# Expert products of a mixture-of-experts stage in three rounded passes instead of one float32 product

## The chip, the cores and the metric

The kernel runs on one core of one Trainium2 chip. The metric is the device time of one execution in microseconds (us), the median over several runs. A profile comes from one further execution of its own.

## What is computed

The reference is a two-layer transformer over x of 2 x 1024 tokens by 256 features. Layer 0 is attention and then a mixture of experts, layer 1 is another attention and a dense gated network. The change concerns the experts of layer 0 alone:

```python
E, K, H, F_EXP = (64, 6, 256, 176)
def _swiglu(x, g, v, o):
    return jax.nn.silu(x @ g) * (x @ v) @ o
...
scores = jax.nn.softmax(x @ w_router.T, axis=-1)
topw, topi = jax.lax.top_k(scores, K)
...
def body(acc, ws):
    g, v, o, cw = ws
    return (acc + cw[:, None] * _swiglu(x, g, v, o), None)
```

Every token goes to 6 of 64 experts. Everything is float32.

## The kernel before, in words

The five engines have a program each: TensorE (PE), VectorE (DVE), ScalarE (ACT), GpSimd (POOL) and SyncE (SP, which issues most transfers). The order on each engine is written by hand; semaphores, counted up with `then_inc` and awaited with `wait_ge`, tie them together. An engine works through its program strictly in order.

The router gives every token its places in a table `slots` in memory, 256 rows for each of the 64 experts, and tokens beyond 256 go to overflow tiles that a later stage, `moe_overflow`, computes. `moe_experts` then takes the experts one after the other. It writes them in rounds of four (`QUAD`), since weights and rows have four buffers: `quad(0)`, a loop over the middle 14 rounds, and `quad(15)`. In names such as `down(g, b - 1)`, g is the round and b the expert in it; here e is the expert's number, 4g + b. For an expert e the steps are:

- SP `load`: the expert's 256 rows and its weights, five transfers; the gate and value weights lie side by side in `ex_wgv` (128 partitions x 2 x 368), the output weights in `ex_wo` (128 x 2 x 256).
- PE `turn`: four 128x128 transposes of the rows into `ex_x_ps` (PSUM, one buffer). DVE `copy_in` brings them to `rowsT` (SBUF, two buffers).
- PE `project`: six float32 matmuls with 256 moving columns into `ex_up_ps` (two buffers), by the helper `expert_up` (L1026).
- ACT `expert_gate`: two Silu activations (L1032, L1033). DVE `expert_hidden`: three multiplications of the gate in SBUF with the value in PSUM into `ex_hid` (L1038 to L1040).
- PE `down`: four float32 matmuls with 256 moving columns into `ex_y_ps` (one buffer), by `expert_down` (L1045, L1046). ACT `copy_out` to `ex_out` (L1504, two buffers), and SP `store` back to `slots` (L1417).

PE's order is project(e), turn(e+1), down(e-1). SP's is store(e), load(e+4). POOL has no arithmetic here; after half of the experts it issues the loads of four overflow tiles in one go (`load_over`).

The helper `three_passes` (L154) and subtractions on POOL (L2480), both used elsewhere in this kernel already, serve layer 1: an operand w is kept as a head, w rounded to the format fp32r that TensorE takes in one pass, and a remainder w - head, also fp32r, and a product is head x head + head x rest + rest x head:

```python
    for a_head, a_rest, b_head, b_rest in terms:
        for a, b in ((a_head, b_head), (a_head, b_rest), (a_rest, b_head)):
            i = pe.matmul(out, a, b, start=n == 0, stop=n == 3 * len(terms) - 1)
```

Of the kernel before, what the change touches and what calls it, by code (L numbers as in the profile page):

```python
# [1367 lines left out]
def moe_experts(nc, m, c, a, slots, wgv, wo, bufs, over_table, over_rows, over_first, over_loaded):  # L1368

    NG4 = NE // QUAD  # L1370
    with ExitStack() as ctx:
        l = Mem(nc, ctx)
        rows = l.sb("rows", [P, QUAD, 2, D])
        xT = l.sb("rowsT", [P, 2, DK, SLOTS])
        gate = l.sb("ex_gate", [P, 2, 2, SLOTS])
        hid = l.sb("ex_hid", [P, 2, 2, SLOTS])
        out = l.sb("ex_out", [P, 2, 2, D])
        up_ps = l.ps("ex_up_ps", [P, 2, 3, 512])
# [4 lines left out]
        stored = [m.sem(f"ex_stored{b}") for b in range(2)]  # L1383
        d = sems(m, "ex", "padded rows_cleared x_turned x_copied up_done gate_done hid_done y_done y_copied")
        region = slots[0:OVER0, :].rearrange("(e t p) d -> e p t d", p=P, t=2)
# [3 lines left out]

        def rounds(eng, quad, first=0):  # L1390

            quad(0)
            with eng.Fori(1, NG4 - 1) as g:
                quad(g)
            quad(NG4 - 1)
# [4 lines left out]
        def is_first(g):  # L1400
            return isinstance(g, int) and g == 0

        with nc.Block() as block:

            @block.sync
            def _(sp):
                def load(e, b):
                    sp.dma_start(rows[:, b], region[bass.ds(e, 1)].rearrange("o p t d -> p (o t) d")
                                 ).then_inc(r_loaded[b], 16)
                    load_expert(sp, wgv[:, b], wo[:, b], w_loaded[b],  # L1410
                                *(a[f"L0_ffn_w{n}"][bass.ds(e, 1)].rearrange("o r n -> (o r) n") for n in "gvo"))

                def quad(g):
                    for b in range(QUAD):
                        e = g * QUAD + b
                        sp.wait_ge(d["y_copied"], e + 1)
                        sp.dma_start(region[bass.ds(e, 1)].rearrange("o p t d -> p (o t) d"), out[:, b % 2]  # L1417
                                     ).then_inc(stored[b % 2], 16)
# [12 lines left out]
                quad(0)  # L1431
                with sp.Fori(1, NG4 - 1) as g:
                    quad(g)
                quad(NG4 - 1)
                for b in range(2):
                    sp.wait_ge(stored[b], 16 * NE // 2)

            @block.gpsimd
            def _(pool):
                pool.wait_ge(d["rows_cleared"], 1)  # L1440
                pool.wait_ge(d["y_copied"], NE // 2)
                for b in range(QUAD):
                    u = QUAD + b
                    load_over(pool, a, slots, over_table, b, over_rows[:, u], wgv[:, u], wo[:, u], over_first)

            @block.tensor
            def _(pe):
                def turn(g, b):

                    e = g * QUAD + b  # L1450
                    if b < QUAD:
                        pe.wait_ge(r_loaded[b], g * 16 + 16)
                    else:
                        pe.wait_ge(r_loaded[0], g * 16 + 32)
                    if not (is_first(g) and b == 0):
                        pe.wait_ge(d["x_copied"], e)
                    for k in range(DK):
# [5 lines left out]
                def project(g, b):  # L1463
                    e = g * QUAD + b
                    pe.wait_ge(w_loaded[b], g * LOADS + LOADS)
                    pe.wait_ge(d["x_copied"], e + 1)
                    if not (is_first(g) and b < 2):
                        pe.wait_ge(d["hid_done"], e - 1)
                    expert_up(pe, wgv[:, b], xT[:, b % 2], up(b % 2)).then_inc(d["up_done"], 1)

                def down(g, b):

                    e = g * QUAD + b
                    pe.wait_ge(d["hid_done"], e + 1)
                    if not (is_first(g) and b == 0):
                        pe.wait_ge(d["y_copied"], e)
                    for t in range(2):
                        i = expert_down(pe, hid[:, b % 2], wo[:, b % QUAD], y_ps[:, t, :], t)
# [11 lines left out]
                turn(0, 0)  # L1490
                rounds(pe, quad)
                down(NG4, -1)

            @block.scalar
            def _(act):
                def copy_out(g, b):
                    e = g * QUAD + b
                    act.wait_ge(d["y_done"], e + 1)
                    if not (is_first(g) and b < 2):
                        if b >= 0:  # L1500
                            act.wait_ge(stored[b % 2], g * 32 + b // 2 * 16)
                        else:
                            act.wait_ge(stored[1], g * 32 - 16)
# [12 lines left out]
                rounds(act, quad)  # L1516
                copy_out(NG4, -1)

            @block.vector
            def _(dve):  # L1520
                def copy_in(g, b):
                    e = g * QUAD + b
                    dve.wait_ge(d["x_turned"], e + 1)
                    if not (is_first(g) and b < 2):
                        dve.wait_ge(d["up_done"], e - 1)
                    dve.tensor_copy(xT[:, b % 2], x_ps[:, :, :]).then_inc(d["x_copied"], 1)  # L1526

                def quad(g):
                    for b in range(QUAD):
                        e = g * QUAD + b  # L1530
                        if not (is_last(g) and b == QUAD - 1):
                            copy_in(g, b + 1)
                        dve.wait_ge(d["gate_done"], e * 2 + 2)
                        if not (is_first(g) and b < 2):
                            dve.wait_ge(d["y_done"], e - 1)
                        expert_hidden(dve, up(b % 2), gate[:, b % 2], hid[:, b % 2]).then_inc(d["hid_done"], 1)

                dve.memset(wo[:, :, 1, :], 0.0).then_inc(d["rows_cleared"], 1)
# [3 lines left out]
                dve.wait_ge(d["padded"], 1)  # L1542
                copy_in(0, 0)
                rounds(dve, quad)

# [1387 lines left out]
```

## Time and profile before

| | |
|---|---|
| median of 3 runs | 2411.26 us (2410.01 to 2414.82) |
| the profiled execution | 2416.01 us, its span in the trace 2414.8 us |
| PE busy over the span | 2062.1 us (85%) |
| DVE, ACT, POOL busy | 1300.1, 1103.1, 689.5 us |
| granted TensorE clock, mean | 0.900 of full |
| stage of the experts in the trace | 902 to 1218 us |

The trace counts its times in us from the first instruction. Durations of one instruction include its way through the engine's pipeline, so two in a row can overlap in their records; the distance from start to start is what an engine can repeat.

### The profile page before, as it was taken

To read this page: it belongs to the slowest core of one execution; us is meant where nothing else is said; L and a number is where in the kernel's file an instruction comes from. 1 tells how busy PE (TensorE), PEld (TensorE's weight loads), DVE (VectorE), ACT (ScalarE), POOL (GpSimd) and SP (SyncE) were. 2 spreads that over 40 slices of the span, in tenths; PEclk is the share of its full clock that TensorE was granted. 3 is DMA by queue.
4 is the path that set the end of the run, shared out by engine and by line. 5 is a ranking of instruction groups with operands and counts; after the bars stand their busy time and mean duration, and the time that the engine had idled before them with its cause. 6 is when DMAs were issued, how large, how long until landed. Compare 5 with 4: busy or idle time off the path is not lost. (4 is left out here: it accounts for less than half of the span.)

```text
span 2414.8 us, 38131 instructions
## 1 busy us (share of the span) xinstructions
PE 2062.1 (85%) x10675; PEld 1330.9 (55%) x10740; DVE 1300.1 (54%) x2746; ACT 1103.1 (46%) x2238; POOL 689.5 (29%) x788
## 2 busy tenths in 40 slices
PE   4877999999860769999974999999789999997698
PEld 1442232332340438888862457777555677775587
DVE  4776888885036224343435766666435555553433
ACT  0672677777410102222211457777424677772322
POOL 0221000000102750020005247777500466661100
PEclk7895899999755589999986999999899899998899
DMA  7943000000102427787742101121100011112000
GB/s 214 289 70 53 2 0 0 0 1 1 40 2 72 165 96 217 224 261 222 225 133 70 35 19 50 43 52 43 43 0 0 10 32 25 30 31 70 0 18 18
DMA packets 186794, 173.73 MB, mean 72 GB/s; under 512 B 20707, under 2 KB 171605, under 8 KB 185686
## 3 DMA queue, kind: packets, MB, share of 16 engines
q1 hardware_dynamic: 174614, 143.23, 21.5%
q0 software_dynamic: 10720, 29.44, 3.8%
q8 instruction: 43, 0.70, 0.1%
q14 instruction: 41, 0.34, 0.0%
q10 hardware_dynamic: 1376, 0.02, 0.0%
HBM read 96.15 MB, written 61.60 MB: 65 GB/s over the span
## 5 line engine op out<-in xcount | busy, mean ns | idle before, releaser
L2480 POOL TENSOR_TENSOR w_rest<-work,w_head 128x512 fp32r<-128x512 f32 (+3 forms) x384 | 395.4, 1042 | 223.6 <-ACT w_head L2437 219.2
L769 DVE TENSOR_REDUCE half_max<-m_ps 128x1 f32<-128x512 f32 x512 | 316.5, 684 | 52.3 <-PE m_ps L694 51.8
L823 ACT ACTIVATE weights<-s_ps 128x512 f32<-128x512 f32 x512 | 266.0, 603 | 99.0 <-PE s_ps L709 99.0
L2326 DVE TENSOR_REDUCE piece_max<-m_ps 128x1 f32<-128x512 f32 (+3 forms) x384 | 201.2, 549 | 202.3 <-PE m_ps L2253 159.4
L2433 ACT ACTIVATE work<-s_ps 128x512 f32<-128x512 f32 (+3 forms) x384 | 187.6, 489 | 100.7 <-PE s_ps L2281 77.4
L2437 ACT ACTIVATE w_head<-work 128x512 fp32r<-128x512 f32 (+3 forms) x384 | 201.4, 524 | 57.0 <-PE o_ps L2290 46.7
L694 PE MATMUL m_ps<-kT,qT 96*128 (+1 forms) x512 | 210.8, 414 | 6.5 <-DVE half_max L769 4.5
L709 PE MATMUL s_ps<-qT,kT 99*128 (+1 forms) x512 | 190.3, 384 | 7.2 <-ACT weights L823 7.2
L2290 PE MATMUL o_ps<-w_head,lat_head 128*128 128x512 f32 (+3 forms) x384 | 184.3, 480 | 1.5 <-POOL w_rest L2480 1.3
L1026 PE MATMUL ex_up_ps<-rowsT,ex_wgv 128*128 128x256 f32 (+1 forms) x768 | 177.9, 382 | 4.3 <-DMA ex_wo<-in_L_ffn_wo_dram 3.5
L1026 PEld LDWEIGHTS ex_up_ps<-rowsT,ex_wgv 128*128 128x128 f32 (+1 forms) x768 | 143.3, 187 | 28.2 <-issue 2.2
L1526 DVE COPY rowsT<-ex_x_ps 128x512 f32<-128x512 f32 x64 | 44.3, 692 | 180.6 <-PE ex_x_ps L1459 180.6
L2273 PE MATMUL s_ps<-q_head,k_head 128*128 128x512 f32 (+3 forms) x384 | 137.7, 359 | 1.5 <-DVE k_rest L2410 1.5
L709 PEld LDWEIGHTS s_ps<-qT,kT 99*128 (+1 forms) x512 | 48.8, 98 | 160.2 <-ACT weights L823 65.9
L721 PE MATMUL o_ps<-weights,v_now 128*32 128x512 f32 x1024 | 136.2, 604 | 0.0
L2290 PE MATMUL o_ps<-w_rest,lat_head 128*128 128x512 f32 (+3 forms) x384 | 133.7, 348 | 0.0
L2273 PE MATMUL s_ps<-q_rest,k_head 128*128 128x512 f32 (+3 forms) x384 | 133.7, 348 | 0.0
L2273 PE MATMUL s_ps<-q_head,k_rest 128*128 128x512 f32 (+3 forms) x384 | 133.1, 347 | 0.0
L2290 PE MATMUL o_ps<-w_head,lat_rest 128*128 128x512 f32 (+3 forms) x384 | 133.0, 346 | 0.0
L859 POOL COPY v_now<-v 128x83 f32 (+1 forms) x64 | 16.0, 256 | 373.9 <-PE o_ps L721 368.7
L1294 POOL DMA_INDIRECT slots<-work,slot x96 | 93.7, 976 | 90.8 <-POOLq L1096 61.8
L2250 PE MATMUL m_ps<-k_head,qT 128*128 128x256 bf16 (+3 forms) x358 | 112.2, 344 | 7.6 <-DVE piece_max L2326 5.8
(361 smaller groups left out, 4117.0 us busy)
## 6 DMA issues: line engine op xcount, KB each, us to landing
slots<-zero SPq DMA_DIRECT2D x8, 3456.0 KB, 27.5
rows<-slots SPq DMA_DIRECT2D x64, 256.0 KB, 2.8
slots<-ex_out SPq DMA_DIRECT2D x64, 256.0 KB, 2.1
ex_wgv<-in_L_ffn_wg_dram SPq DMA_DIRECT2D x72, 176.0 KB, 2.8
ex_wgv<-in_L_ffn_wv_dram SPq DMA_DIRECT2D x72, 176.0 KB, 3.3
ex_wo<-in_L_ffn_wo_dram SPq DMA_DIRECT2D x72, 128.0 KB, 3.1
oT<-work SPq DMA_DIRECT2D x64, 128.0 KB
w_down<-l_inverse SPq DMA_DIRECT2D x32, 256.0 KB
```

The lines of the kernel that those rows point to most:

```text
L694: pe.matmul(m_ps[:, BANK[u], :], q_g[0:QK0, g, j, qt * P:(qt + 1) * P], k_g[0:QK0, g, j, kh * 512:(kh + 1) * 512], start=True, stop=True). ...
L709: pe.matmul(s_ps[:, BANK[u], :], k_g[0:ROWS0, g, j, kt * P:(kt + 1) * P], q_g[0:ROWS0, g, j, qh * 512:(qh + 1) * 512], start=True, stop=Tr ...
L721: i = pe.matmul(o_ps[32 * j:32 * j + 32, :], v_now[:, kt, VW * j:VW * j + 32], w[:, s % 2 * 4 + j, :], start=kt == 0, stop=kt == TB - 1, s ...
L769: dve.tensor_reduce(half_max[:, u:u + 1], m_ps[:, BANK[u], :], AX.X, ALU.max).then_inc(max_done, 1)
L823: act.activation(w[:, s % 2 * 4 + j, :], s_ps[:, BANK[4 * s + j], :], ACT.Exp, scale=HD ** -0.5).then_inc(w_done, 1)
L1026: i = pe.matmul(out[j][0:w], wgv[:, k, j * P:j * P + w], xT[:, k, :], start=k == 0, stop=k == DK - 1)
L2273: pe.matmul(s_ps[:, u, c0:512], ks[:, keys], qs[:, qh, c0:512], start=i == 0, stop=False)
L2290: x = pe.matmul(o_ps[:, qh, c0:512], ls[:, kt, :], ws[:, s % 3, c0:512], start=kt == 0 and i == 0, stop=s in LAST and i == 2)
L2326: dve.tensor_reduce(piece_max[:, qt, k0 // 512:k0 // 512 + 1], m_ps[:, r % 2, 0:n], AX.X, ALU.max).then_inc(d["max_done"], 1)
L2433: act.activation(w[:, s % 3, c0:512], s_ps[:, s % 3, c0:512], ACT.Exp, scale=SM1).then_inc(d["w_done"], 1)
L2437: act.activation(w_head[:, s % 3, c0:512], w[:, s % 3, c0:512], ACT.Copy).then_inc(d["w_head_done"], 1)
L2480: pool.tensor_tensor(w_rest[:, s % 3, c0:512], w[:, s % 3, c0:512], w_head[:, s % 3, c0:512], ALU.subtract).then_inc(d["w_rest_done"], 1)
```

## The change

In `moe_experts` each operand gets a head and a remainder. ACT rounds the weights (`gv_head`, `o_head`) and the hidden values (`ex_hid_head`), POOL subtracts the heads from the weights (`gv_rest`, `o_rest`), and DVE rounds and subtracts the turned rows (`rowsT_head`, `rowsT_rest`) and subtracts for the hidden values (`ex_hid_rest`). The projections become 18 matmuls and the down products 12. The down product is done two experts behind the projection instead of one, and the turn two ahead. SP no longer waits for the output before it loads the next weights into a buffer, but for the steps that read them. POOL's four overflow loads come one after each of the rounds 8 to 11, and it subtracts between them.

```diff
             def _(sp):
                 def quad(g):
                     for b in range(QUAD):
                         e = g * QUAD + b
-                        sp.wait_ge(d["y_copied"], e + 1)
-                        sp.dma_start(region[...], out[:, b % 2]).then_inc(stored[b % 2], 16)
+                        sp.wait_ge(d["x_turned"], e + 1)
+                        sp.wait_ge(d["gv_rested"], e + 1)
+                        sp.wait_ge(d["o_rested"], e + 1)
                         if not is_last(g):
                             load(e + QUAD, b)
...
+                        if exists(g, b - 2):
+                            store(g, b - 2)
...
             def _(pool):
+                def quad(g):
+                    for b in range(QUAD):
+                        if exists(g, b + 2):
+                            rest_up(g, b + 2)
+                        if exists(g, b + 1):
+                            rest_down(g, b + 1)
...
+                for i in range(QUAD):
+                    quad(NG4 // 2 + i)
+                    load_over(pool, a, slots, over_table, i, ...)
...
             def _(pe):
                 def quad(g):
                     for b in range(QUAD):
                         project(g, b)
-                        if not (is_last(g) and b == QUAD - 1):
-                            turn(g, b + 1)
-                        if not (is_first(g) and b == 0):
-                            down(g, b - 1)
+                        if exists(g, b + 2):
+                            turn(g, b + 2)
+                        if exists(g, b - 2):
+                            down(g, b - 2)
...
             def _(act):
                         expert_gate(act, up(b % 2), gate[:, b % 2], d["gate_done"])
-                        if not (is_first(g) and b == 0):
-                            copy_out(g, b - 1)
+                        if exists(g, b + 2):
+                            head_up(g, b + 2)
+                        if exists(g, b + 1):
+                            head_down(g, b + 1)
+                        head_hidden(g, b)
+                        if exists(g, b - 2):
+                            copy_out(g, b - 2)
...
             def _(dve):
+                    dve.tensor_copy(x_head[:, b % 2], x_ps[:, :, :]).then_inc(d["x_headed"], 1)
+                    dve.wait_ge(d["x_headed"], e + 1)
+                    dve.tensor_tensor(x_rest[:, b % 2], x_ps[:, :, :], x_head[:, b % 2], ALU.subtract
+                                      ).then_inc(d["x_rested"], 1)
...
+                        if exists(g, b + 2):
+                            copy_in(g, b + 2)
+                        dve.wait_ge(d["h_headed"], e + 1)
+                        if not is_first(g):
+                            dve.wait_ge(d["y_done"], e - QUAD + 1)
+                        dve.tensor_tensor(h_rest[:, b], hid[:, b % 2], h_head[:, b], ALU.subtract).then_inc(d["h_rested"], 1)
```

How this moves the instructions is seen in three places. On PE, in the loop over the middle rounds, one expert reads like this before:

```order
L1026 MATMUL ex_up_ps<-rowsT,ex_wgv 128x256 [waits ex_hid_done,ex_x_copied]
L1026 MATMUL ex_up_ps<-rowsT,ex_wgv 128x256 x3
L1026 MATMUL ex_up_ps<-rowsT,ex_wgv 112x256 x2
L1459 MATMUL ex_x_ps<-ident,rows 128x128 [waits ex_x_copied,ex_r_loaded2]
L1459 MATMUL ex_x_ps<-ident,rows 128x128 x3
L1045 MATMUL ex_y_ps<-ex_wo,ex_hid 128x256 [waits ex_y_copied,ex_hid_done]
L1046 MATMUL ex_y_ps<-ex_wo,ex_hid 128x256
```

and like this after (the first pass of each kind; the projection has 18 rows of this sort and the down product 12):

```order
L154 MATMUL ex_up_ps<-rowsT_head,gv_head 128x256 [waits ex_hid_done]
L154 MATMUL ex_up_ps<-rowsT_rest,gv_head 128x256
L154 MATMUL ex_up_ps<-rowsT_head,gv_rest 128x256
...
L1501 MATMUL ex_x_ps<-ident,rows 128x128 [waits ex_x_rested]
L1501 MATMUL ex_x_ps<-ident,rows 128x128 x3
L1526 REGISTER_ALU [waits ex_o_rested,ex_h_rested]
L154 MATMUL ex_y_ps<-o_head,ex_hid_head 128x256 [waits ex_y_copied]
L154 MATMUL ex_y_ps<-o_rest,ex_hid_head 128x256
L154 MATMUL ex_y_ps<-o_head,ex_hid_rest 128x256
```

The turn now waits for DVE's second step on the previous rows (`ex_x_rested`), and the down product for the remainders of POOL and DVE. On DVE one expert in the same loop has the copy and three products before:

```order
L1526 COPY rowsT<-ex_x_ps 128x512 [waits ex_up_done,ex_x_turned]
L1533 ISA
L1038 TENSOR_TENSOR ex_hid<-ex_gate,ex_up_ps 64x256 [waits ex_y_done,ex_gate_done]
L1039 TENSOR_TENSOR ex_hid<-ex_gate,ex_up_ps 64x256
L1040 TENSOR_TENSOR ex_hid<-ex_gate,ex_up_ps 48x256
```

and after:

```order
L1038 TENSOR_TENSOR ex_hid<-ex_gate,ex_up_ps 64x256 [waits ex_h_rested,ex_h_headed,ex_gate_done]
L1039 TENSOR_TENSOR ex_hid<-ex_gate,ex_up_ps 64x256
L1040 TENSOR_TENSOR ex_hid<-ex_gate,ex_up_ps 48x256
L1608 REGISTER_ALU
L1611 CAST rowsT_head<-ex_x_ps 128x512 [waits ex_up_done,ex_x_turned]
L1613 TENSOR_TENSOR rowsT_rest<-ex_x_ps,rowsT_head 128x512 [waits ex_x_headed]
L1629 TENSOR_TENSOR ex_hid_rest<-ex_hid,ex_hid_head 128x512 [waits ex_y_done,ex_h_headed]
```

The products moved ahead of the copy, and two subtractions are new; the last has both of its inputs in SBUF. On POOL, where there was nothing before the overflow loads, the rounds 8 to 11 now read like this (two subtractions for each expert, four experts, and then one overflow load):

```order
L1458 TENSOR_TENSOR gv_rest<-ex_wgv,gv_head 128x736 [waits ex_gv_headed]
L1466 TENSOR_TENSOR o_rest<-ex_wo,o_head 128x512 [waits ex_o_headed]
L1362 TENSOR_LOAD over_table
L1362 ISA x2
L1364 DMA orows<-slots 128x256
L1011 ISA
L1011 DMA ex_wgv<-in_L_ffn_wg_dram 128x2x176
L1012 DMA ex_wgv<-in_L_ffn_wv_dram 128x2x176
L1013 DMA ex_wo<-in_L_ffn_wo_dram 128x256
```

So the next subtraction stands behind the five transfers that POOL issues itself.

## Rows read from the trace of the kernel before

**Rows 1.** A stretch: length; PE, PEld, DVE, ACT, POOL busy; clock, DMA share, GB/s.

```profile
918.00:1212.00 294.00, 292.11 (x1473) 253.58 (x1472) 119.48 (x245) 76.33 (x184) 12.40 (x20) 1.00 0.77 230
```

**Rows 2.** Timeline of one expert: start us, duration us, engine, line, instruction, count [idle before].

```profile
1041.42 2.75 PE L1026 MATMUL ex_up_ps<-rowsT,ex_wgv 128*128 128x256 f32 x12
...
1042.46 0.40 SPq L1417 DMA_DIRECT2D slots<-ex_out  x1
...
1044.01 0.60 PE L1459 MATMUL ex_x_ps<-ident,rows 128*128 128x128 f32 x4
...
1044.29 0.38 ACT L1032 ACTIVATE ex_gate<-ex_up_ps 128x256 f32<-128x256 f32 x1 [1.99 <-PE ex_up_ps L1026]
...
1044.45 0.60 PE L1045 MATMUL ex_y_ps<-ex_wo,ex_hid 128*128 128x256 f32 x2
1044.57 0.36 ACT L1033 ACTIVATE ex_gate<-ex_up_ps 48x256 f32<-48x256 f32 x1
...
1045.20 0.34 SPq L1014 DMA_DIRECT2D ex_wo<-in_L_ffn_wo_dram  x1
...
1046.18 2.75 PE L1026 MATMUL ex_up_ps<-rowsT,ex_wgv 128*128 128x256 f32 x12
```

**Rows 3.** Timeline of layer 1's last stage, products in three passes of 256 columns.

```profile
2370.07 0.28 PE L154 MATMUL y_ps<-down_head,hid_head 128*128 128x256 f32 x1
...
2370.19 0.28 PE L154 MATMUL y_ps<-down_rest,hid_head 128*128 128x256 f32 x1
```

**Rows 4.** Groups by shape on DVE in the experts' stage: count, busy us, mean ns.

```profile
L1526 DVE COPY rowsT<-ex_x_ps 128x512 f32<-128x512 f32 x57 | 39.4, 692 | 158.8 <-PE ex_x_ps L1459 158.8
...
L1038 DVE TENSOR_TENSOR ex_hid<-ex_gate,ex_up_ps 64x256 f32<-64x256 f32 x57 | 24.1, 423 | 1.8
```

**Rows 5.** Groups by shape over the whole span: subtractions on POOL in layer 1.

```profile
L2480 POOL TENSOR_TENSOR w_rest<-work,w_head 128x512 fp32r<-128x512 f32 x192 | 253.4, 1322 | 200.9 <-ACT w_head L2437 200.5
...
L2480 POOL TENSOR_TENSOR w_rest<-work,w_head 128x256 fp32r<-128x256 f32 x64 | 48.2, 752 | 2.2
```

**Rows 6.** Timeline of layer 1's last stage: splits on ACT and DVE.

```profile
2250.22 3.90 ACT L167 ACTIVATE up_head<-work 128x1024 fp32r<-128x1024 f32 x4 [1.61 <-PEq L83]
...
2273.56 0.68 DVE L2802 TENSOR_TENSOR hid_rest<-hid,hid_head 128x512 fp32r<-128x512 f32 x1
...
2274.74 0.62 ACT L2763 ACTIVATE hid_head<-hid 128x512 fp32r<-128x512 f32 x1
```

**Rows 7.** Timelines of three places where DVE and POOL work at once.

```profile
1424.16 3.99 POOL L2480 TENSOR_TENSOR w_rest<-work,w_head 128x512 fp32r<-128x512 f32 x3
...
1426.91 1.79 DVE L2362 TENSOR_TENSOR q_rest<-qT,q_head 128x512 fp32r<-128x512 f32 x1
...
1719.36 5.04 POOL L2480 TENSOR_TENSOR w_rest<-work,w_head 128x512 fp32r<-128x512 f32 x4
1721.19 3.50 DVE L2372 SCALAR_TENSOR_TENSOR x<-w_down,weight,x 128x256 f32<-128x256 f32 x1 [1.90 <-DMA w_down<-slots,slot]
...
100.47 0.75 DVE L412 TENSOR_TENSOR rot_oth<-qkv_ps,rot 128x256 f32<-128x256 f32 x2
100.54 1.16 POOL L472 TENSOR_TENSOR rest<-val,stack 128x512 f32<-128x512 f32 x1 [3.04 <-ACT stack L520]
```

**Rows 8.** Two short stretches, the start and POOL's overflow loads; columns as in rows 1.

```profile
908.00:910.00 2.00, 2.00 (x6) 1.64 (x5) 0.00 (x0) 0.00 (x0) 0.00 (x0) 0.50 0.98 304
...
1076.00:1080.00 4.00, 3.63 (x19) 2.81 (x17) 1.96 (x4) 0.90 (x3) 3.21 (x6) 1.00 1.05 351
```

**Rows 9.** The page's transfers: count, KB each, median us from issue to landing.

```profile
ex_wo<-in_L_ffn_wo_dram SPq DMA_DIRECT2D x72, 128.0 KB, 3.1
```

**Rows 10.** Timeline at the stage's start and end.

```profile
907.39 4.24 PE L1026 MATMUL ex_up_ps<-rowsT,ex_wgv 128*128 128x256 f32 x12 [1.56 <-DMA ex_wo<-in_L_ffn_wo_dram]
...
1217.53 0.60 ACT L1504 ACTIVATE ex_out<-ex_y_ps 128x512 f32<-128x512 f32 x1 [2.15 <-PE ex_y_ps L1046]
...
1223.13 0.48 DVE L1652 MEMSET ov_hid<- 128x512 f32 x1 [8.10 <-PEq L1403]
```

More of the change, by code:

```diff
@@ L1373, in moe_experts @@
         rows = l.sb("rows", [P, QUAD, 2, D])
-        xT = l.sb("rowsT", [P, 2, DK, SLOTS])
+        x_head, x_rest = l.sb("rowsT_head", [P, 2, DK, SLOTS], F32R), l.sb("rowsT_rest", [P, 2, DK, SLOTS], F32R)
+        gv_head, gv_rest = l.sb("gv_head", [P, 2, DK, WC], F32R), l.sb("gv_rest", [P, 2, DK, WC], F32R)
+        o_head, o_rest = l.sb("o_head", [P, QUAD, 2, D], F32R), l.sb("o_rest", [P, QUAD, 2, D], F32R)
         gate = l.sb("ex_gate", [P, 2, 2, SLOTS])
         hid = l.sb("ex_hid", [P, 2, 2, SLOTS])
+        h_head, h_rest = l.sb("ex_hid_head", [P, QUAD, 2, SLOTS], F32R), l.sb("ex_hid_rest", [P, QUAD, 2, SLOTS], F32R)
         out = l.sb("ex_out", [P, 2, 2, D])
@@ L1388, in up, with rounds @@
             return [up_ps[:, u, j, 0:SLOTS] for j in range(3)]
-        def rounds(eng, quad, first=0):
+        def rounds(eng, quad):
             quad(0)
@@ L1401, in is_first, with exists @@
             return isinstance(g, int) and g == 0
+        def exists(g, b):
+            return not (is_last(g) and b >= QUAD) and not (is_first(g) and b < 0)
         with nc.Block() as block:
@@ L1430, in _ @@
                     load(b, b)
[L1431 to L1434, printed above, removed]
+                rounds(sp, quad)
+                store(NG4, -2)
+                store(NG4, -1)
                 for b in range(2):
@@ L1439, in _, with rest_up, rest_down @@
             def _(pool):
[L1440 to L1444, printed above, removed]
+                def rest_up(g, b):
+                    e = g * QUAD + b
+                    pool.wait_ge(d["gv_headed"], e + 1)
+                    pool.tensor_tensor(gv_rest[:, b % 2].rearrange("p k n -> p (k n)"),
+                                       wgv[:, b % QUAD].rearrange("p k n -> p (k n)"),
+                                       gv_head[:, b % 2].rearrange("p k n -> p (k n)"), ALU.subtract
+                                       ).then_inc(d["gv_rested"], 1)
+                def rest_down(g, b):
+                    e = g * QUAD + b
+                    pool.wait_ge(d["o_headed"], e + 1)
+                    pool.tensor_tensor(o_rest[:, b % QUAD].rearrange("p k n -> p (k n)"),
+                                       wo[:, b % QUAD].rearrange("p k n -> p (k n)"),
+                                       o_head[:, b % QUAD].rearrange("p k n -> p (k n)"), ALU.subtract
+                                       ).then_inc(d["o_rested"], 1)
+                def quad(g):
[4 more added lines that the diff above has]
+                            rest_down(g, b + 1)
+                rest_up(0, 0)
+                rest_up(0, 1)
+                rest_down(0, 0)
+                quad(0)
+                with pool.Fori(1, NG4 // 2) as g:
+                    quad(g)
+                for i in range(QUAD):
+                    quad(NG4 // 2 + i)
+                    load_over(pool, a, slots, over_table, i, over_rows[:, QUAD + i], wgv[:, QUAD + i], wo[:, QUAD + i], over_first)
+                with pool.Fori(NG4 // 2 + QUAD, NG4 - 1) as g:
+                    quad(g)
+                quad(NG4 - 1)
             @block.tensor
@@ L1477, in down @@
                     for t in range(2):
-                        i = expert_down(pe, hid[:, b % 2], wo[:, b % QUAD], y_ps[:, t, :], t)
+                        tokens = slice(t * P, t * P + P)
+                        i = three_passes(pe, y_ps[:, t, :], [(h_head[:, u, k, tokens], h_rest[:, u, k, tokens], o_head[:, u, k, :],
+                                                             o_rest[:, u, k, :]) for k in range(2)])
                     i.then_inc(d["y_done"], 1)
@@ L1498, in copy_out @@
                     act.wait_ge(d["y_done"], e + 1)
[L1499 to L1503, printed above, removed]
+                    if b < 0:
+                        act.wait_ge(stored[b % 2], g * 32 - 16)
+                    elif not is_first(g):
+                        act.wait_ge(stored[b % 2], g * 32)
                     act.activation(out[:, b % 2], y_ps[:, :, :], ACT.Copy).then_inc(d["y_copied"], 1)
@@ L1543, in _ @@
                 copy_in(0, 0)
+                copy_in(0, 1)
                 rounds(dve, quad)
```

65 lines of the change are left out of this document (49 added, 16 removed).

## The prediction

> **What bounds the kernel now.** I first took the busy times by stretch, since the change touches one stage of many. Over the middle of the experts' stage PE is busy 292.11 of 294 us at the full clock, 1.00, while DVE has 119.48, ACT 76.33 and POOL 12.40 us [rows 1]. So this stage lasts as long as PE's stream of instructions, and nothing else there has a price. The timeline of one expert gives that stream's parts [rows 2]: the projection takes from 1041.42 to 1044.01, 2.59 us; the turn to 1044.45, 0.44 us; the down product to 1046.18, 1.73 us; together 4.76 us an expert, and 64 of them are 304.6 us of the 316 us of the stage. A float32 product stands there as two records for each matmul, so one matmul with 256 columns costs about 0.43 us.
>
> **PE's new stream.** The same shape in fp32r (128x128 weights, 256 columns) runs in the last stage of layer 1, where each start comes 0.12 us behind the one before [rows 3]. Three passes are 0.36 us instead of 0.43. The projection becomes 18 x 0.12 = 2.16 us, the down product 12 x 0.12 = 1.44 us, the turn stays at 0.44: 4.04 us an expert. If PE stays the bound, the change is worth 0.72 us an expert, 46 us in all.
> A rule of the Trainium skill would give more: "TensorE: Matmul & The Clock Gate" (Step-by-step: what each phase is for) has a matmul take as many cycles as it has columns. By that, 256 columns at 2.4 GHz are 0.107 us and 30 of them 3.2 us, an estimate from that page; the row with 0.12 us is this form of product itself, and I go by it.
>
> **What the other engines get.** Per expert, from the nearest rows:
> DVE: three products, 3 x 0.43 = 1.29 us, and the rounding copy at 0.69 us [rows 4]; the subtraction from PSUM at 0.69 us and that of the hidden values at 0.68 us, both like the subtraction of 512 columns in layer 1 [rows 6]. Sum 3.35 us against 4.04.
> ACT: the gates 0.64 us from start to end [rows 2]; 512 columns take 0.62 us and 1024 take 3.90 / 4 = 0.975 us [rows 6], so the 736 columns of `gv_head` take about 0.78 us; two more copies of 0.62 and the output copy of 0.60 [rows 6, 10]. Sum 3.26 us.
> POOL: 512 columns take 1.32 us and 256 take 0.75 us [rows 5], that is 2.2 ns a column, so `gv_rest` with 736 columns takes about 1.82 us. With `o_rest` at 1.32 us the sum is 3.14 us. The uncontended bound below is the 1.16 us of a float32 subtraction of 512 columns [rows 7]; above it, 1.65 and 2.25 us for the two, if every one met a subtraction of DVE, which I estimate by adding a quarter.
> All three are under 4.04 us. But DVE and POOL are no longer free of each other.
>
> **The wait that the sums hide.** DVE's subtraction with both inputs in SBUF took 1.79 us where POOL was in a row of subtractions, and 0.68 us elsewhere [rows 6, 7]. A DVE instruction that starts inside a gapless row of four POOL subtractions took 3.50 us: 1721.19 plus 3.50 lies behind the end of the fourth, 1719.36 plus 5.04 [rows 7]. With one input in PSUM nothing is lost: two multiplications of that kind beside a POOL subtraction take 0.75 us together [rows 7]. So in the changed kernel only `ex_hid_rest` can be held up, and then until POOL's pair of subtractions is over; its end is 0.55 us later, since some of its own time had passed.
> The Trainium skill speaks against this change here: "SBUF — State Buffer" (SBUF: two separate sides) says that a DVE instruction with two SBUF inputs and a GpSimd instruction exclude each other for a whole instruction. The trace agrees for 1.79 against 0.68 us; for 3.50 us DVE waited for more than the running one. By the page the wait is the rest of `o_rest`, which is the same in the chain below.
>
> **The chain that then sets the pace.** After the end of project(e): the gates end 0.92 us later (1044.01 to 1044.57 plus 0.36 [rows 2]); `gv_head` of e+2 takes 0.78, `gv_rest` 1.82, `o_rest` 1.32, during which `ex_hid_rest` of e becomes ready and waits; it ends 0.55 after them; then the products of e+1, 1.29, and both steps on the rows of e+3, 1.41. Only now may PE turn e+4, since `ex_x_ps` has one buffer; in its order stand turn 0.44, down(e) 1.44 and project(e+3) 2.16 us. With 0.3 us for hand-offs between engines (an estimate; one from PE to ACT is 0.28 us [rows 2], but that is in the 0.92 already) this is 12.43 us for three experts, 4.15 us each. It is a little over PE's own 4.04, and I take it: 63 x 4.15 + 2.16 = 263.6 us from the first projection's start to the last one's end.
>
> **Start and end.** The first projection starts at 907.39 now, when its weights are there [rows 10]; it now waits for 0.78 + 1.82 + 0.1 us more, until 910.1. There PE ran at a granted clock of 0.50 [rows 8] (the projection took 4.24 us, later 2.59 [rows 2, 10]), and at half the clock 18 passes cost 2.2 us more. After the last projection: 0.92 + 1.29 + 0.62 + 0.68 + 1.44 + 0.60 + 0.3 = 5.9 us until the last output copy. So it ends at 910.1 + 2.2 + 263.6 + 5.9 = 1181.8 us.
> **POOL's overflow loads.** The four keep POOL busy 12.40 us [rows 1], 3.1 us each, some 3.4 with the read of the table before it (an estimate), and POOL's next subtraction stands behind it. POOL rests about 1 us an expert, so the next `gv_rest` is 2.4 us late. It has a reserve of about 2 us before its projection needs it, and `ex_hid_rest` meets no subtraction meanwhile. Between 0 and 2.5 us for each of four; the transfers themselves bring the DMA share to 1.05 for a while, at 351 GB/s [rows 8]. I take 1.5 us each, 6 us. Then the copy ends at 1187.8 instead of 1217.53 + 0.60 = 1218.1: 30.3 us less.
> **The move on SP.** The last store is no longer queued behind the last overflow loads. From the last copy's end to the next stage were 5.0 us (to 1223.13 [rows 10]); issue and landing of one store are about 0.4 and, taken as that of a weight, 3.1 us [rows 2, 9]: 1.5 us less.
> **Sum.** 2416.01 - 30.3 - 1.5 = 2384.2 us for the profiled execution. The median of the runs is 4.75 us under that execution, so the forecast is 2379.5 us.
>
> **What DMA costs.** An expert moves 230 GB/s x 4.76 us, about 1.09 MB [rows 1, 2]. At 4.15 us that is 264 GB/s and a share of 0.88. The engines moved 351 GB/s when pressed [rows 8], so the rate is hidden. The lead: load(e+4) may go when `o_rest` of e is done, about 0.8 us after project(e) ends, SP needs 3.1 us for its six issues (1042.46 to 1045.54 [rows 2]) and landing takes 3.1 us [rows 9]; `gv_head` of e+4 is due 2 x 4.15 + 0.9 = 9.2 us after project(e). About 2 us remain. Without that cover, each us late is paid in full by ACT, behind which the head of the hidden values and the output copy are queued, and PE's down product waits for both.
>
> **Rivals.**
> 1. PE stays the bound at 4.04 and the overflow loads are absorbed: 7 + 6 us less, 2366. For it: DVE may reach its subtraction before POOL begins a pair. Against: the three engines lock into one rhythm.
> 2. DVE and POOL slow each other more: with 1.65 and 2.25 us the chain grows by 0.76 us, 0.25 an expert, 16 us; landings up to 2 us late in rounds 8 to 11 add some 8: 2403.
> 3. Slower than before: `ex_hid_rest` starts while POOL always has more work, so it waits for both subtractions each time. DVE then has 2.67 + 3.14 + 0.55 = 6.4 us an expert, 1.6 over 4.76: 103 us more, 2514. The point from which it decides: DVE's 3.35 us plus a wait of 1.4 us. Against: POOL rests in each expert, as its work comes only after ACT's, which comes after PE's; the wait pins itself to POOL's end. For: the 3.50 us row.
> 4. The change does its work on PE but gains nothing, because loads land late: 0.6 us an expert late gives 2411. The landing would have to double everywhere.
>
> **Chances.** The forecast's case 0.55 (2371 to 2392), rival 1 0.12, rival 2 0.2, rival 3 0.07, rival 4 0.06. From PE's floor in rival 1 to a little beyond rival 2 the range is 2364 to 2406. About 0.2% (5 us) is what a measurement can tell from no change: faster 0.87, the same 0.05, slower 0.08.
>
> **What would show it.** Starts of the passes 0.12 us apart; the distance between two projections 4.1 to 4.2 us with PE waiting at the turn for `rowsT_rest`; `ex_hid_rest` lasting 1.2 to 1.4 us, its end tied to that of `o_rest`; `gv_rest` near 1.8 us; the stage ending near 1188 us, and nothing else moved. I am wrong if ACT waits for weights in the regular rounds, or if other DVE instructions than `ex_hid_rest` grow.

## The result and the profile after

The changed kernel takes 2369.91 us (median of 8 runs, 2359.68 to 2374.04) against 2412.68 us for the kernel before on the same chip (8 runs, 2410.01 to 2419.49): 42.8 us less, ratio 0.9813 with a 95% interval of 0.9795 to 0.9831. The forecast was 2379.5 with a range of 2364 to 2406, so the direction and the range held, and the time is 9.6 us under the forecast. The profiled execution took 2367.76 us, its span 2366.2 us.

First the stage, in two stretches (length; busy PE, PEld, DVE, ACT, POOL; clock, DMA share, GB/s), to be held against [rows 1]:

```profile
918.00:1180.00 262.00, 253.89 (x2129) 248.88 (x2128) 246.83 (x377) 187.15 (x376) 203.59 (x145) 1.00 0.89 266
...
1040.00:1080.00 40.00, 39.23 (x332) 38.47 (x331) 38.81 (x59) 28.95 (x59) 34.02 (x28) 1.00 0.91 272
```

PE is still busy nearly all the time, but DVE, which had 119 of 294 us before, now shows 247 of 262. A part of that is waiting inside an instruction, as the groups tell (count, busy us, mean ns, idle before):

```profile
L1458 POOL TENSOR_TENSOR gv_rest<-ex_wgv,gv_head 128x736 fp32r<-128x736 f32 x62 | 110.8, 1787 | 50.5 <-ACT gv_head L1555 50.5
L1629 DVE TENSOR_TENSOR ex_hid_rest<-ex_hid,ex_hid_head 128x512 fp32r<-128x512 f32 x64 | 87.4, 1365 | 1.4 <-ACT ex_hid_head L1570 1.4
L1466 POOL TENSOR_TENSOR o_rest<-ex_wo,o_head 128x512 fp32r<-128x512 f32 x63 | 84.7, 1344 | 0.9 <-ACT o_head L1563 0.9
...
L1613 DVE TENSOR_TENSOR rowsT_rest<-ex_x_ps,rowsT_head 128x512 fp32r<-128x512 f32 x62 | 42.9, 692 | 2.1
```

`ex_hid_rest` lasts 1.37 us where the same work takes 0.68 [rows 6]; `rowsT_rest`, with an input in PSUM, is untouched at 0.69. One turn of the rhythm, from the timeline (start us, duration us, engine, line, instruction):

```profile
1003.77 0.66 PE L1501 MATMUL ex_x_ps<-ident,rows 128*128 128x128 f32 x4
...
1004.21 0.37 ACT L1033 ACTIVATE ex_gate<-ex_up_ps 48x256 f32<-48x256 f32 x1
1004.47 0.81 ACT L1555 ACTIVATE gv_head<-ex_wgv 128x736 fp32r<-128x736 f32 x1
...
1005.36 1.78 POOL L1458 TENSOR_TENSOR gv_rest<-ex_wgv,gv_head 128x736 fp32r<-128x736 f32 x1 [1.01 <-ACT gv_head L1555]
1007.10 1.29 POOL L1466 TENSOR_TENSOR o_rest<-ex_wo,o_head 128x512 fp32r<-128x512 f32 x1
...
1007.59 1.34 DVE L1629 TENSOR_TENSOR ex_hid_rest<-ex_hid,ex_hid_head 128x512 fp32r<-128x512 f32 x1
1008.97 0.42 DVE L1038 TENSOR_TENSOR ex_hid<-ex_gate,ex_up_ps 64x256 f32<-64x256 f32 x1
...
1011.01 0.69 DVE L1613 TENSOR_TENSOR rowsT_rest<-ex_x_ps,rowsT_head 128x512 fp32r<-128x512 f32 x1
...
1011.76 0.66 PE L1501 MATMUL ex_x_ps<-ident,rows 128*128 128x128 f32 x4
```

The projection ends at 1003.77, where the turn starts. POOL's pair is over at 1008.39 and `ex_hid_rest` 0.54 us later; the rows are split at 1011.70, and PE turns the next ones at 1011.76. The chain forecast is there, link for link, but it only just touches PE: two experts of PE's own stream end at the same moment. The distance from one turn's start to the next is called a step below. The steps are 3.96 to 4.08 us in the quiet rounds (those away from the start and the overflow loads), mean 4.03, and four steps at POOL's overflow loads are 4.94, 4.73, 4.75 and 4.73 us.

The stage is best measured between two marks that both kernels have: DVE's clearing of `ex_wo` at its start and its clearing of `ov_hid` for the next stage. Before: 900.08 to 1223.13, 323.05 us. After: 901.21 to 1182.75, 281.54 us.

```profile
900.08 1.76 DVE L1538 MEMSET ex_wo<- 128x2048 f32 x1 [11.82 <-PEq L1286]
```

```profile
901.21 1.76 DVE L1631 MEMSET ex_wo<- 128x2048 f32 x1 [11.41 <-PEq L1286]
...
1182.75 0.48 DVE L1746 MEMSET ov_hid<- 128x512 f32 x1 [7.43 <-PEq L1411]
```

In two more profiles of the changed kernel it was 281.70 and 281.45. The change of 41.5 us in this stage is nearly the whole result. What lies behind the second mark took 1191.7 us before and 1183.5, 1188.5 and 1188.9 us in those three profiles; with variants of this stage it went from 1184.0 to 1194.2 with no order in it. So the 8.2 us that the first pair of profiles shows there are not put down to the change, and the experiments are compared by stage as well as by time.

### The profile page after: what moved, and what is told of

Read it like the earlier page. It is cut to its first block and busy times, and to the rows that moved or that the text cites. A ratio compares the mean times of both kernels' runs of the same rounds, so it can differ in the third digit from the quotient of the medians.

```text
span 2366.2 us, 40266 instructions
## 1 busy us (share of the span) xinstructions
PE 2014.7 (85%) x11315; PEld 1321.4 (56%) x11380; DVE 1425.6 (60%) x2874; ACT 1216.4 (51%) x2430; POOL 886.9 (37%) x916
## 5 line engine op out<-in xcount | busy, mean ns | idle before, releaser
L1458 POOL TENSOR_TENSOR gv_rest<-ex_wgv,gv_head 128x736 fp32r<-128x736 f32 x64 | 114.3, 1786 | 69.5 <-ACT gv_head L1555 69.5
L1970 PE MATMUL q_ps<-w_q,qaT 96*128 96x512 f32 x256 | 115.2, 599 | 0.7
L154 PE MATMUL ex_up_ps<-rowsT_head,gv_head 128*128 128x256 f32 (+1 forms) x384 | 108.2, 282 | 1.0 <-POOL gv_rest L1458 1.0
```

## The experiments

The interval behind each time is that of the ratio to the kernel before, from the same chip. The experiments come from three chips. The changed kernel was run again on two of them: 2370.52 us (0.9811 to 0.9844) beside the one-pass run, the down product one expert behind and the overflow loads from SP; 2369.14 us (0.9799 to 0.9834) beside the tail, POOL giving way and the one pass without POOL. The four experiments up to "More work on POOL" come from the third chip, where only the kernel before ran beside them; they are compared with the changed kernel by stage, and a difference in time to it there is one between chips. The code is shown shortened.

> The changed kernel itself, beside the others on the same chip, for direct comparison. Expected 2370 us. Its profile also tells whether the stages behind the experts gain again: they took 8.2 us less than before in its first profile. If that belongs to the change, they take 1183 to 1192 us against 1191.7 again with the start of the overflow stage within 1 us of the first time; if it is a matter of the granted clock in single executions, it wanders by several us.

> The changed kernel once more, on the chip of the last variants, for direct comparison: 2370 us, the experts' stage 281.6 us from the clearing of the buffers to the clearing of the next stage's.

Both came out so; the stages behind wandered, as told above.

**The form of the product.** The splits stay, PE multiplies the heads in float32:

```diff
-  i = three_passes(pe, up(u)[j]..., [(gv_head, gv_rest, x_head, x_rest) for k in range(DK)])
+  i = pe.matmul(up(u)[j]..., gv_head[..].bitcast(F32), x_head[..].bitcast(F32), ...)   # down likewise
```

> All splits, orders and waits of the changed kernel stay, but the products are float32 products of the heads alone (the remainders are computed and not used). It tells the form of the product from the new order. Theory A (PE's stream sets the pace): 2.59 + 1.73 + 0.44 = 4.76 us an expert as before, so the kernel lies 0.72 x 64 = 46 us over the changed one, within 5 us of the kernel before. Rival (part of the gain comes from the new order and from SP's earlier loads): 15 us or more under the kernel before.

2413.56 us, ratio 1.0008 (0.9993 to 1.0024). From the sixth on the steps were 4.75 or 4.76 us, the stage 323.68 us against 323.05 before.

```profile
918.00:1200.00 282.00, 280.89 (x1418) 244.32 (x1418) 245.48 (x357) 176.87 (x355) 191.03 (x139) 1.00 0.79 233
```

DVE and POOL do all that they do in the changed kernel, and the time is the old one. On balance the new order, the earlier loads and all splits together are worth nothing; the gain is PE's 0.35 us for three passes (their starts lie 0.117 us apart) instead of 0.43 for one float32 product. The balance has two sides: the first projection comes 2.3 us later after the clearing and the end of the stage takes 1.3 us more, while from the first pass to the last it is 302.3 us instead of 305.3, since the overflow loads, which cost the kernel before two steps of 6.20 and 5.70 us, cost nothing here: with 0.7 us of rest an expert more, the stage takes them in.

**Only the down product in float32**, without `o_rest` and `ex_hid_rest`:

```diff
-  three_passes(pe, y_ps[:, t, :], [(h_head, h_rest, o_head, o_rest) ...])
+  pe.matmul(y_ps[:, t, :], h_head[..].bitcast(F32), o_head[..].bitcast(F32), ...)
-  rest_down(g, b + 1)                 # POOL
-  dve.tensor_tensor(h_rest[:, b], hid[:, b % 2], h_head[:, b], ALU.subtract)
```

> The down product as a float32 product of the heads, without POOL's o_rest and DVE's ex_hid_rest (remainders of the down product are left out); the projection stays in three passes. So DVE never meets POOL's lock. Theory A (PE's stream sets the pace): 1.73 instead of 1.44 us in PE's stream, 4.33 us an expert, 18 us slower than the changed kernel, or 15 where the freed POOL also takes away its 3 us at the overflow loads. Rival (the waits between POOL and DVE cost something): less than 12 us slower.

2382.24 us (0.9835 to 0.9900); the stage 293.51 us, 12.0 more than in the changed kernel. After the start every step was 4.29 or 4.30 us. That is 0.26 over 4.03, 15.6 us in 59 steps, less the 3.0 us at the overflow loads and 1.6 in the fourth step (2.77 us for 4.35); the last 1 us is in the tail. The stage lies on the rival's mark of 12 us, and the times, from two chips, can't tell either way; but something in the rival is true: 2.11 + 0.44 + 1.73 is 4.28, so PE ran with no wait here, and the changed kernel has a few hundredths of waiting in its 4.03.

**No subtractions on POOL** after the first experts, but for 16 columns each, so that later experts are multiplied with old remainders:

```diff
-  pool.tensor_tensor(gv_rest[:, b % 2]..., wgv[:, b % QUAD]..., gv_head[:, b % 2]..., ALU.subtract)
+  pool.tensor_tensor(gv_rest[:, b % 2, 0, 0:16], wgv[:, b % QUAD, 0, 0:16], gv_head[..], ALU.subtract)
```

> POOL subtracts in full only for the first two (gv_rest) and four (o_rest) experts, and 16 columns for each of the later ones; all passes stay, later ones use stale remainders. So ex_hid_rest takes 0.68 us and the chain over POOL is gone. Theory A (PE's own stream is the bound, the chain lies just under it): 4.0 to 4.05 us an expert and the four long steps at the overflow loads gone, 3 to 4 us faster than the changed kernel. Rival (the chain binds in part): the pace falls to 30 x 0.117 + 0.44 = 3.95 us and the kernel is 8 us faster.

2367.90 us (0.9785 to 0.9844), the stage 276.67 us, 4.9 less. A stretch with PE busy throughout, and the group of `ex_hid_rest`:

```profile
1000.00:1040.00 40.00, 40.00 (x344) 40.00 (x344) 32.45 (x61) 30.10 (x61) 4.40 (x21) 1.00 0.90 268
```

```profile
L1637 DVE TENSOR_TENSOR ex_hid_rest<-ex_hid,ex_hid_head 128x512 fp32r<-128x512 f32 x27 | 18.4, 681 | 0.0
```

The steps are 3.96 to 3.99, mean 3.975 us, at the overflow loads too, and `ex_hid_rest` is back at 0.68. From the first turn to the last it is 251.2 us instead of 258.4, 7.2 less: 3.0 at the overflow loads, 1.0 in the fourth step, and 0.05 us in each of the others. In the tail 2.3 us of it are lost again, and not to POOL: the granted clock was 0.86 and 0.68 in the last two stretches there (1160 to 1166 and 1166 to 1174), where PE had waited 1.9 us for a copy; the changed kernel, after a wait of 1.6 us, kept 0.99 or more. The truth lies between the two expectations: PE sets the pace at 3.975 us, and the chain leans on it for 0.05 more.

**More work on POOL:**

```diff
+  pool.tensor_tensor(extra[:, :], wo[:, b % QUAD, 0, :], wo[:, b % QUAD, 1, :], ALU.subtract)
   pool.tensor_tensor(o_rest[:, b % QUAD]..., ...)
```

> One more subtraction of 256 columns (0.70 to 0.75 us) on POOL in each expert, ahead of o_rest; its result is not used. POOL's sum becomes 3.8 us, still under PE's 4.04. Theory A (PE is the bound and the others have room for what their sums leave): 4.04 us an expert, at most 2 us slower. Theory B (the chain over the gates, gv_head, POOL's pair, ex_hid_rest, the rows and PE's turn stands only about 0.1 us under three experts of PE): the chain becomes 11.97 + 0.72 = 12.7 us for three experts, 4.2 to 4.25 us each: 11 to 14 us slower than the changed kernel.

2392.34 us (0.9903 to 0.9955), the stage 301.74 us, 20.2 more than in the changed kernel. The size is worse than either theory had, and the regular step, 4.13 us, is neither's. Its timeline:

```profile
1002.28 1.76 POOL L1459 TENSOR_TENSOR gv_rest<-ex_wgv,gv_head 128x736 fp32r<-128x736 f32 x1
1004.01 1.19 POOL L1469 TENSOR_TENSOR ex_extra<-ex_wo 128x256 f32<-128x256 f32 x1
1005.16 1.29 POOL L1471 TENSOR_TENSOR o_rest<-ex_wo,o_head 128x512 fp32r<-128x512 f32 x1
1006.41 1.76 POOL L1459 TENSOR_TENSOR gv_rest<-ex_wgv,gv_head 128x736 fp32r<-128x736 f32 x1
...
1003.15 1.45 DVE L1634 TENSOR_TENSOR ex_hid_rest<-ex_hid,ex_hid_head 128x512 fp32r<-128x512 f32 x1
```

POOL has no gap left: 1.73 + 1.15 + 1.25 = 4.13 us. The 256 columns took 1.19 us, not the 0.75 of [rows 5]: `ex_hid_rest`, which had come during `gv_rest`, ended at 1004.60, 0.56 us after it, so it went first and POOL waited for it. So the two wait for each other, and a sum over POOL needs DVE's 0.45 us in it. Then the steps at the overflow loads reached 6.2 us, and once, with POOL's queue full, this happened (DVE, then POOL):

```profile
1146.56 6.34 DVE L1634 TENSOR_TENSOR ex_hid_rest<-ex_hid,ex_hid_head 128x512 fp32r<-128x512 f32 x1
...
1144.99 1.77 POOL L1459 TENSOR_TENSOR gv_rest<-ex_wgv,gv_head 128x736 fp32r<-128x736 f32 x1
1146.73 0.72 POOL L1469 TENSOR_TENSOR ex_extra<-ex_wo 128x256 f32<-128x256 f32 x1
...
1151.09 1.25 POOL L1471 TENSOR_TENSOR o_rest<-ex_wo,o_head 128x512 fp32r<-128x512 f32 x1
```

DVE waited through five more POOL subtractions, until POOL ran dry at 1152.34, and PE's step there was 9.02 us. Against the changed kernel, the 20.2 us are 3.0 in the quiet steps ahead of the overflow loads, 9.7 in the 18 steps around them, 6.6 in that one and the next and 1.9 in the tail, less 1.0 in the rest. That is the mechanism of the prediction's slower rival, brought about by 0.72 us more work on POOL.

**One pass, to see what stands behind PE:**

```diff
-  i = three_passes(pe, ...)
+  i = pe.matmul(up(u)[j]..., gv_head[:, u, k, cols], x_head[:, u, k, :], ...)   # down likewise
```

> Leaves out the passes with remainders (head x head alone), so PE needs only 0.72 + 0.48 + 0.44 = 1.6 us an expert, while ACT, DVE and POOL do all they did. It lays bare what stands behind PE. Theory A (PE alone sets 4.04 us an expert; behind it comes DVE with 3.35 us of its own work and a full wait of 0.6 to 0.7 us for POOL): 3.8 to 4.0 us an expert, no more than 15 us faster than the changed kernel. Theory B (a chain over ACT, POOL, DVE and PE of about 4.0 us an expert sets the pace together with PE): 2.4 us go out of the chain of three experts, and DVE's own 3.35 us become the bound: 3.4 to 3.5 us an expert, 35 us faster.

> Head x head alone and, besides, POOL subtracts 16 columns for each expert instead of all. Beside the kernel with one pass and full subtractions (3.4 to 3.9 us an expert, mean 3.6) it gives the price of POOL's work and of the lock with PE out of the way. Theory (POOL's two subtractions, 3.04 us, and one wait of 0.46 us for DVE make it the bound there at 3.5 us): the pace falls to DVE's own sum, 3.35 to 3.4 us, and to no less than the loads allow (SP waited for and 297 GB/s moved there already): 10 to 16 us less than the kernel with one pass. Rival (the loads are the bound there): less than 5 us.

2344.89 us (0.9704 to 0.9750) and 2341.22 us (0.9669 to 0.9709); the stages 258.60 and 252.46 us. From 925 to 1030 in the first the group of `o_rest`, the stretch, and ACT's wait for the loads (us in total, times, longest); and a stretch of the second:

```profile
L1466 POOL TENSOR_TENSOR o_rest<-ex_wo,o_head 128x512 fp32r<-128x512 f32 x29 | 50.4, 1739 | 0.0
```

```profile
925.00:1030.00 105.00, 63.89 (x406) 56.63 (x406) 100.21 (x175) 84.76 (x176) 99.85 (x59) 0.87 0.97 297
```

```profile
ACT gv_head L1556 <- DMA ex_wo<-in_L_ffn_wo_dram: 16.8, 22, 1.7
```

```profile
1000.00:1040.00 40.00, 20.93 (x157) 18.12 (x157) 35.88 (x66) 31.79 (x68) 7.99 (x27) 1.00 0.98 299
```

With one pass POOL hardly rests, because each `o_rest` is 0.45 us longer for letting DVE in: 1.74 instead of 1.29. Neither expectation had that. But where POOL runs without a gap the steps are 3.40 us; the mean of the quiet steps (the sixth to the 39th) is 3.58, and the wait that the trace shows for the difference is ACT's for weights, at a DMA share of 0.97. Without POOL's work the steps start at 3.37 us, near DVE's own sum of 3.35, and then the loads stop most of that too: the mean is 3.53. So POOL's work costs 0.05 us an expert there, 1.9 us in the quiet steps, and most of the 6.1 us that the stage gains lies at the overflow loads and behind them; that is nearer to the rival (the loads, less than 5 us) than to the theory. Behind PE's 3.98 us stand the loads at 3.5 to 3.6 us, then POOL with DVE at 3.40 and DVE at 3.37, all close together.

**The down product one expert behind:**

```diff
-  if exists(g, b - 2):
-      down(g, b - 2)
+  if exists(g, b - 1):
+      down(g, b - 1)        # copy_out and store likewise
```

> Undoes one part: the down product, its output copy and the store are one expert behind the projection again. Theory A: PE's stream is as long, but down(e-1) stands 2.16 + 0.44 us behind the end of project(e-1), while its hidden values need 0.92 (gates) + 1.29 (products) + 0.62 (head) + 0.7 to 1.4 (remainder) = 3.5 to 4.2 us: PE waits 0.9 to 1.6 us each time, 4.9 to 5.6 us an expert, 55 to 100 us slower than the changed kernel and slower than the kernel before. Rival: DVE comes to ex_hid_rest ahead of POOL's pair and the wait is under 0.5 us: 4.4 us an expert, 25 us slower than the changed kernel.

2391.12 us (0.9884 to 0.9934), 20.6 over the changed kernel; the stage 307.12 us, 25.6 more. The rival's size came out by the stage, not its reason: the steps alternate between 3.99 and 4.91 to 4.98 us, up to the overflow loads. In every long one PE waits:

```profile
1002.22 1.28 POOL L1465 TENSOR_TENSOR o_rest<-ex_wo,o_head 128x512 fp32r<-128x512 f32 x1
...
1002.55 1.51 DVE L1627 TENSOR_TENSOR ex_hid_rest<-ex_hid,ex_hid_head 128x512 fp32r<-128x512 f32 x1
...
1004.11 0.39 PE L154 MATMUL ex_y_ps<-o_head,ex_hid_head 128*128 128x256 f32 x1 [0.73 <-DVE ex_hid_rest L1627]
```

The expectation left 1.88 us out of the cover: between project(e-1) and down(e-1) PE also does a turn and down(e-2), 4.5 us in all. The remainder is ready 5.2 us after the projection. What is missing comes in one lump every second expert; that a late step gives the others time is the likely reason, but no run shows it. With the passes in place, the second expert of distance is worth 0.4 us an expert: without it 25.6 of the 41.5 us are lost.

**The overflow loads from SP, and the tail:**

```diff
-  load_over(pool, ...)      # after each of POOL's rounds 8 to 11
+  load_over(sp, ...)        # after each of SP's rounds 8 to 11
```

> SP issues the four overflow loads instead of POOL, one after each of the rounds 8 to 11. The changed kernel loses 0.9, 0.7, 0.7 and 0.7 us (3.0 us in all) at them. Theory A (PE waits because POOL's subtractions stand behind the issues): the four long steps go and the kernel is 3 us faster. Rival (the load on the DMA engines, or a late landing, makes the steps long): the loss stays or grows, 0 to 5 us slower, since SP's next loads are now queued behind them.

2368.15 us (0.9770 to 0.9835), 2.4 less, which is within the scatter of the times; the stage 278.60 us, 3.0 less, and the four long steps are gone; one of 4.33 us is left. The theory's sum is right, its reason not quite. In the changed kernel the place looks so (POOL, then DVE, then PE):

```profile
1063.90 1.78 POOL L1458 TENSOR_TENSOR gv_rest<-ex_wgv,gv_head 128x736 fp32r<-128x736 f32 x1
1065.64 1.76 POOL L1466 TENSOR_TENSOR o_rest<-ex_wo,o_head 128x512 fp32r<-128x512 f32 x1
...
1063.99 2.25 DVE L1629 TENSOR_TENSOR ex_hid_rest<-ex_hid,ex_hid_head 128x512 fp32r<-128x512 f32 x1
...
1069.07 0.66 PE L1501 MATMUL ex_x_ps<-ident,rows 128*128 128x128 f32 x4 [0.77 <-DVE rowsT_rest L1613]
```

PE did not wait for a late `gv_rest`. POOL's 3.2 us of issues (from 1060.70) moved its subtraction to the moment at which DVE came: `ex_hid_rest` waited 1.6 us instead of 0.7, and the rows' split behind it was late by the difference.

```diff
+  if is_last(g) and b == QUAD - 1:
+      copy_out(g, b - 2)
+      head_hidden(g, b)
```

> Two small edits on the changed kernel: SP issues the overflow loads (as in the run that moved them, 3.0 us of the stage), and with the last expert ACT brings the output copy of two experts before ahead of the head of the hidden values, which waits for DVE. At the end of the stage the changed kernel has PE waiting 1.6 us for that copy and 0.8 us for the next one. Theory (that queue is the tail's cost): the last copy comes 1.6 to 1.9 us earlier, in all 4.5 to 5 us of the stage less than in the changed kernel. Rival (the hidden values of the last expert become late in turn): 3 us in all.

2367.73 us (0.9786 to 0.9819); the stage 278.43 us, only 0.2 less than without the second edit. PE's waits in the tail went from the 1.52 and 0.78 us of that run to twice 0.78 us, and then the last copy waited instead (ACT, then SP):

```profile
1174.80 0.60 ACT L1584 ACTIVATE ex_out<-ex_y_ps 128x512 f32<-128x512 f32 x1 [2.68 <-DMA slots<-ex_out]
```

```profile
1169.56 0.35 SPq L1364 DMA_DIRECT2D orows<-slots  x1
...
1171.69 0.34 SPq L1014 DMA_DIRECT2D ex_wo<-in_L_ffn_wo_dram  x1
1172.08 3.71 SPq L1424 DMA_DIRECT2D slots<-ex_out  x3
```

Its buffer is free when the store of two experts before has landed, and that store is queued behind the last overflow tile's loads. Neither theory nor rival had this third wait.

**POOL gives way**, on top of these two edits:

```diff
+  pool.wait_ge(d["h_rested"], g * QUAD + b + 1)
   rest_down(g, b + 1)
```

> The kernel of the two small edits, and POOL's subtraction o_rest of the next expert now waits until ex_hid_rest of this one is done. Theory (PE is held up a little by ex_hid_rest waiting for o_rest; without POOL's subtractions the pace was 3.975 us): ex_hid_rest takes 0.68 us, POOL's pair spreads out to 3.5 to 3.8 us an expert, and the pace is 3.97 us instead of 4.035: 3.5 to 4 us less. Rival (POOL then has no room left in its own loop, and SP's loads, which wait for o_rest, come later): no gain, or up to 5 us slower around the overflow loads.

2367.41 us (0.9783 to 0.9817); the stage 276.39 us, 2.0 less than without it. Its waits, from 930 to 1160 (us in total, times, longest):

```profile
POOL o_rest L1474 <- DVE ex_hid_rest L1639: 46.6, 58, 1.1
...
ACT gv_head L1561 <- DMA ex_wo<-in_L_ffn_wo_dram: 7.0, 11, 1.7
```

`ex_hid_rest` took 0.68 us, and the quiet steps were 3.975 us, PE's own. But SP may load only after `o_rest`, which is now later: at the overflow tiles ACT waits for weights, and three steps of 4.74, 4.30 and 4.35 us are back. Theory and rival both hold, in different rounds, and the theory's 3.5 to 4 us come to 2.0 in sum. This is the fastest stage with the whole computation, 5.2 us under the changed kernel's; in the times of whole runs the difference, 2367.41 against 2369.14 us, is within their scatter.

## Why the prediction came out as it did

- **The form of the product is the gain.** Right: the float32 run gives the old time. The passes start 0.117 us apart where 0.12 was taken; PE's stream is 3.975, not 4.04 us. It sets the pace almost alone, where the forecast had a chain over four engines do so. By the rule that the prediction took from the Trainium skill ("TensorE: Matmul & The Clock Gate", Step-by-step: what each phase is for) they would be 0.107 us apart; the measurement decides.
- **Sums of the other engines.** Right to 0.05 us each in the quiet rounds: `gv_head` 0.81 us, `gv_rest` 1.78, `o_rest` 1.29, the rows 0.69 each. Only `ex_hid_rest` grew there, to 1.2 to 1.4 us, its end tied to that of `o_rest`; at the overflow loads it took up to 2.25 us.
- **The chain.** This is the step that missed. It is the right chain, but the term of 12.43 us for three experts was too large. To the end of the rows' split the trace has 0.81 + 0.78 + 1.74 + 1.29 + 0.54 + 1.28 + 1.42 and 0.07 us between them, 7.93 us, where the prediction had 8.39. The 0.3 us for hand-offs are already in the durations; the gates took 0.81 for 0.92; and `gv_rest` is repeated after 1.74 us, though its record lasts 1.78. That brings the chain to 4.0 us an expert, hardly more than PE's own; without POOL's subtractions the steps became only 0.05 us shorter. From the first projection's start to the last one's are 258.6 us (911.08 to 1169.66); without the 3.0 us at the loads and the 1.9 us that half the clock cost, 63 steps of 4.03 instead of 4.15 us: 7.8 us.
- **The overflow loads.** 3.0 us instead of 6, and by another way than told: the prediction held that `ex_hid_rest` meets no subtraction there, and that meeting is the cost.
- **The start.** Right: the first projection came 9.9 us after the clearing of the buffers where 10.0 follow from the prediction's 910.1. It ran from 911.08 at a granted clock of 0.50 (the half level) and took 4.0 us, 1.9 more than later ones, where 2.2 were taken.
- **The tail.** 8.2 us instead of 5.9, from the end of the last projection at 1171.8 to 1179.98. The sum had one down product in it, but PE has three to do there, each behind the output copy of the one before, since `ex_y_ps` has one buffer. From the copy to the next stage it was 2.8 us instead of 5.0, 2.2 less where 1.5 was forecast.
- **The sum.** -7.8 (pace), -3.0 (loads), -0.4 (start), +2.3 (tail) and -0.7 (store) give -9.6 us; the stage fell by 41.5 where 31.8 was forecast, 9.7 more. That the time is off by nearly the same 9.6 us is partly luck: the forecast put the median 4.75 us under the profiled execution, but it came out 2.15 us above it, and the first profile was 8.2 us shorter behind the stage, which the change does not account for.
- **The rivals.** The first, PE as the bound with the loads absorbed (2366), is half of what came: the pace was PE's, the loads cost 3 us. The second, more mutual slowing, exists (`o_rest` of 1.73 to 1.79 us at the overflow tiles and in the one-pass run) but not in the quiet rounds. The third, DVE shut out, is real and one POOL instruction away, though it cost 20 us there and not 103. The fourth had no sign: the landing stayed at 3.1 us [rows 9], and ACT waited 1.0 us in all for weights.

The Trainium skill's rule of "SBUF — State Buffer" (SBUF: two separate sides), an exclusive lock between a DVE instruction with two SBUF inputs and a GpSimd one for a whole instruction, is what most of the rows show: DVE is done 0.55 us after the end of the subtraction that ran when it came. The rows of 2.0, 2.8, 3.5 and 6.34 us go beyond it: there DVE waited through later subtractions too.

## What to carry to other kernels

When a product's form shortens PE's stream by a sixth, count what the others then need per turn including what they wait for each other: here it fell from 4.76 to 3.98 us, and the loads, POOL with DVE and DVE alone all stood 0.4 to 0.6 us under it. A chain over several engines is to be summed by distances from start to start, with no hand-offs on top of durations that contain them. And a POOL that works beside DVE's subtractions in SBUF is best left a gap in each turn: busy 3.03 of 4.03 us it cost 0.05 us an expert, and with no gap left it cost 20 us in all, most of them once the overflow loads had made it late.

## What the runs showed of the hardware

- DVE and POOL take turns: in most records a DVE instruction with both inputs in SBUF that comes during a POOL subtraction goes ahead of the next one, which then lasts 0.45 us longer if it follows at once. But it can be passed over: for one subtraction in the changed kernel (four records of 2.0 us, as at 1072.36), for a whole `gv_rest` in the one-pass run (three of 2.8 us) and in the run with more on POOL (four of 3.5 us), and there once for five subtractions (6.34 us). How long before the running subtraction's end it comes does not tell which: with 0.2 us left it was passed over at 1072.36, yet served at once at 1068.93 and all through the one-pass run's quiet rounds, and the rows of 3.5 us came with 1.2 us left. What decides stays open.
- A DVE subtraction with one input in PSUM was not held up: `rowsT_rest` took 0.69 us in all 62 records beside POOL's subtractions.
- The granted clock of a stretch is a mix of its two levels (2.4 and 1.2 GHz). With PE busy for 63.89 of 105 us in the one-pass run it was 0.87; with the three passes it was 1.00. Yet with PE busy for only 58.11 us of the same stretch in the run without POOL's work it was 0.97, and 1.00 from 1000 to 1040 there.
- The store's queue on SP matters at a stage's end: an output copy waited 0.8 us for a store that stood behind five issues of loads for the next stage.
